# First attention: where keys and values are taken from PSUM, and where key blocks and guarded values are made

## The edit

The moments and the normalization of the first four tiles come first on VectorE. After them stand `wq_lo` and the bias additions of keys and values, which free `psS` and `psP`, and TensorE goes on after these. The high key blocks are made after group 0 of the queries, the low ones after group 1, and the guarded values after group 2; TensorE waits for all that before the first scores only. The mask `v_is_number` moves from `qT` to `a_pT`, as `qT` is now being written while the mask is in use. VectorE's loop over the four groups of the first batch is written out; the second batch keeps its loop. The matrix products are the same.

```diff
@@ -144,7 +144,7 @@
         a_rd = [sb(f"a_rd{u}", [P, HEADS]) for u in range(2)]
         bv_row = sb("bv_row", [CTX, DIM])
         v_f, v_guarded = [a_y[0:CTX, b, :] for b in range(BATCH)], [a_y[0:CTX, 2 + b, :] for b in range(BATCH)]
-        v_is_number = [qT[0:CTX, b, 0:DIM].bitcast(u32) for b in range(BATCH)]
+        v_is_number = [a_pT[0:CTX, 4 * b:4 * b + 4, :].rearrange("p h n -> p (h n)").bitcast(u32) for b in range(BATCH)]
         kT = a_p[0][:].rearrange("p h k -> p (h k)")[:, 0:KC * BATCH * CTX].rearrange("p (c n) -> p c n", c=KC)
         inner.close()
         inner = ExitStack()
@@ -623,8 +623,8 @@
                     for c in range(KC):
                         last = pe.matmul(psP[0:CTX, b, :], ctxT[:, c, b * CTX:(b + 1) * CTX], wv_raw[:, c, :], start=c == 0, stop=c == KC - 1)
                 last.then_inc(S["kv_made"], 1)
+                pe.wait_ge(S["kv_made"], 2)
                 pe.wait_ge(S["w_split"], 1)
-                pe.wait_ge(S["kv_ready"], 1)
 
                 def queries(b, g):
                     pe.wait_ge(S["a_h"], 4 * g + (b * HALF + 4))
@@ -670,6 +670,8 @@
                         pe.wait_ge(S["a_zfree"], 2 * HALF + 2)
                     with pe.Fori(0, QUADS) as g:
                         queries(b, g)
+                    if b == 0:
+                        pe.wait_ge(S["kv_ready"], 1)
                     scores(b, 0, 0)
 
                     def chunk(o, final):
@@ -1416,15 +1418,23 @@
                 steps.did(nc.vector.memset(v_all[0:CTX, :, :, HEAD_DIM:HEAD_DIM + 1], 1.0))
                 nc.vector.memset(a_pT[:], 0.0).then_inc(S["pT_clear"], 1)
                 dve.wait_ge(S["const"], 16 * len(CONSTS))
-                dve.wait_ge(S["kv_made"], 1)
-                steps.did(nc.vector.tensor_tensor(kT, psS[:, :, 0:BATCH * CTX], bk_col[:].unsqueeze(2).broadcast_to([P, KC, BATCH * CTX]), ALU.add))
-                for b in range(BATCH):
-                    steps.did(nc.vector.tensor_tensor(v_f[b], psP[0:CTX, b, :], bv_row[:], ALU.add))
-                    steps.did(nc.vector.memset(v_guarded[b], 0.0))
-                steps.settle()
-                for b in range(BATCH):
-                    steps.did(nc.vector.tensor_tensor(v_is_number[b], v_f[b], v_f[b], ALU.is_equal))
-                for part in (0, 1):
+                nc.vector.memset(wait_sink[:], 0.0).then_inc(S["a_zfree"], 2)
+                dve.wait_ge(S["a_zfree"], 2)
+                nc.vector.memset(wait_sink[:], 0.0).then_inc(S["a_x1"], 4)
+
+                def keys_values_out():
+                    dve.wait_ge(S["kv_made"], 1)
+                    steps.did(nc.vector.tensor_tensor(kT, psS[:, :, 0:BATCH * CTX], bk_col[:].unsqueeze(2).broadcast_to([P, KC, BATCH * CTX]), ALU.add))
+                    for b in range(BATCH):
+                        steps.did(nc.vector.tensor_tensor(v_f[b], psP[0:CTX, b, :], bv_row[:], ALU.add))
+                    steps.settle()
+                    nc.vector.memset(wait_sink[:], 0.0).then_inc(S["kv_made"], 1)
+
+                def query_weights_low():
+                    dve.wait_ge(S["w_hi"], 1)
+                    nc.vector.tensor_tensor(wq_lo[:], w_raw[:, :, 0:DIM], wq_hi[:].bitcast(f32), ALU.subtract).then_inc(S["w_split"], 1)
+
+                def key_blocks(part):
                     for j in range(GROUP):
                         r = slice(j * HEAD_DIM, (j + 1) * HEAD_DIM)
                         for b in range(BATCH):
@@ -1435,22 +1445,20 @@
                             else:
                                 steps.did(nc.vector.tensor_tensor(kbd_lo[at], src, kbd_hi[at].bitcast(f32), ALU.subtract))
                     steps.settle()
+
+                def values_guarded():
                     for b in range(BATCH):
-                        if part == 0:
-                            steps.did(nc.vector.copy_predicated(v_guarded[b], v_is_number[b], v_f[b]))
-                steps.settle()
-                for b in range(BATCH):
-                    steps.did(nc.vector.tensor_copy(v_all[0:CTX, b, :, 0:HEAD_DIM], v_guarded[b].rearrange("p (h d) -> p h d", h=HEADS)))
-                steps.settle()
-                dve.wait_ge(S["w_hi"], 1)
-                nc.vector.tensor_tensor(wq_lo[:], w_raw[:, :, 0:DIM], wq_hi[:].bitcast(f32), ALU.subtract).then_inc(S["w_split"], 1)
-                steps.did(nc.vector.memset(a_mx[0][:], 0.0))
-                nc.vector.memset(a_mx[1][:], 0.0).then_inc(S["kv_ready"], 1)
-                nc.vector.memset(wait_sink[:], 0.0).then_inc(S["a_zfree"], 2)
-                dve.wait_ge(S["a_zfree"], 2)
-                nc.vector.memset(wait_sink[:], 0.0).then_inc(S["a_x1"], 4)
-
-                def queries(b, g):
+                        steps.did(nc.vector.memset(v_guarded[b], 0.0))
+                        steps.did(nc.vector.tensor_tensor(v_is_number[b], v_f[b], v_f[b], ALU.is_equal))
+                    steps.settle()
+                    for b in range(BATCH):
+                        steps.did(nc.vector.copy_predicated(v_guarded[b], v_is_number[b], v_f[b]))
+                    steps.settle()
+                    for b in range(BATCH):
+                        steps.did(nc.vector.tensor_copy(v_all[0:CTX, b, :, 0:HEAD_DIM], v_guarded[b].rearrange("p (h d) -> p h d", h=HEADS)))
+                    steps.settle()
+
+                def queries(b, g, between=None):
                     for m in range(4):
                         steps.did(nc.vector.bn_stats(a_st[:, m, :], X[:, 4 * g + m, :]))
                     steps.settle()
@@ -1463,6 +1471,8 @@
                         t = 4 * g + m
                         last = dve_normalize(a_z[:, m, :], X[:, t, :], a_mv[:, m, 0:1], a_norm[:, t:t + 1] if isinstance(t, int) else a_norm[:, bass.ds(t, 1)])
                     last.then_inc(S["a_h"], 4)
+                    if between:
+                        between()
                     for m in range(4):
                         dve.wait_ge(S["a_hhi"], 4 * g + (b * HALF + m + 1))
                         at = (slice(None), slice(None), slice(m * P, (m + 1) * P))
@@ -1514,16 +1524,32 @@
                     for a in tiles:
                         dve_normalize(a_y[:, a, :], a_y[:, a, :], a_mv2[:, a, 0:1], a_rs2[:, a, 1:2]).then_inc(S["a_yn"], 1)
 
+                def first_weights():
+                    query_weights_low()
+                    keys_values_out()
+
                 for b in range(BATCH):
-                    for g in range(QUADS - 1):
-                        dve.wait_ge(S[f"tiles_in{g}"], 16 * (b + 1))
-                    with dve.Fori(0, QUADS - 1) as g:
-                        steps.loop(g, 4)
-                        queries(b, g)
-                    steps.end(QUADS - 1)
-                    steps.loop(0, 0)
-                    dve.wait_ge(S[f"tiles_in{QUADS - 1}"], 16 * (b + 1))
-                    queries(b, QUADS - 1)
+                    if b == 0:
+                        dve.wait_ge(S["const"], 16 * len(CONSTS))
+                        for g in range(QUADS):
+                            dve.wait_ge(S[f"tiles_in{g}"], 16)
+                            queries(0, g, first_weights if g == 0 else None)
+                            if g < 2:
+                                key_blocks(g)
+                            if g == 2:
+                                values_guarded()
+                                steps.did(nc.vector.memset(a_mx[0][:], 0.0))
+                                nc.vector.memset(a_mx[1][:], 0.0).then_inc(S["kv_ready"], 1)
+                    else:
+                        for g in range(QUADS - 1):
+                            dve.wait_ge(S[f"tiles_in{g}"], 16 * (b + 1))
+                        with dve.Fori(0, QUADS - 1) as g:
+                            steps.loop(g, 4)
+                            queries(b, g)
+                        steps.end(QUADS - 1)
+                        steps.loop(0, 0)
+                        dve.wait_ge(S[f"tiles_in{QUADS - 1}"], 16 * (b + 1))
+                        queries(b, QUADS - 1)
                     maxima(b, 0, 0)
 
                     def chunk(o, first, final):
```

## The program it belongs to

```python
x = x + _L0_xattn_ref(ctx_1024, _layernorm(x), Wq, bq, Wk, bk, Wv, bv, gamma, beta)
x = x + _L0_ffn_ref(_layernorm(x), ...)          # attention and mixture of experts
x = x + _L1_xattn_ref(_layernorm(x), ctx_1024, ...)
x = x + _L1_ffn_ref(_layernorm(x), ...)          # tree

def _L0_xattn_ref(encoded, decoded, Wq, bq, Wk, bk, Wv, bv, gamma, beta):
    q = decoded @ Wq.T + bq                      # to (B, 16, Sq, 32)
    k = encoded @ Wk.T + bk                      # to (B, 16, 77, 32)
    v = encoded @ Wv.T + bv
    qk = einsum('bhqd,bhkd->bhqk', q, k)
    attn = softmax(where(isnan(qk), -inf, qk))
    attn = where(isnan(attn), 0.0, attn)
    v = where(isnan(v), 0.0, v)
    z = einsum('bhqk,bhkd->bhqd', attn, v)
    return layernorm(z + decoded) * gamma + beta
```

## Where the time went without the edit

| | before |
|---|---|
| time, median of 3 runs (lowest to highest) | 2922.48 us (2919.21 to 2924.15) |
| time of the profiled execution | 2924.78 us |
| its span in the profile | 2922.8 us |
| TensorE matmul busy | 2541.8 us (87%) |
| VectorE busy | 1381.8 us (47%) |
| ScalarE busy | 938.9 us (32%) |
| GpSimd busy | 664.6 us (23%) |
| TensorE busy tenths, first ten of 40 slices (73 us each) | 4887778656 |
| granted TensorE clock, the same slices | 8888878766 |

### Its profile

How to read it: one execution, slowest core, us unless ns; L and a number is a source line. 1 busy time by engine, 2 the same in 40 slices (tenths; PEclk the granted TensorE clock), 3 DMA queues, 4 the chain that set the end, 5 groups by cost and what they waited for, 6 DMA issues and landing times. The chain is left out here.

```text
span 2922.8 us, 37176 instructions
## 1 busy us (share of the span) xinstructions
PE 2541.8 (87%) x13866; PEld 1570.0 (54%) x13866; DVE 1381.8 (47%) x2470; ACT 938.9 (32%) x1366; POOL 664.6 (23%) x739
## 2 busy tenths in 40 slices
PE   4887778656886499999999999979868999999999
PEld 3787678545554356656656656655323444444444
DVE  5356446454776244444444444254574434444343
ACT  1333333333321333434434434143232222222222
POOL 0145215544433222222232222110230000000000
PEclk8888878766887699999999999989989999999999
DMA  4002000112201344443543443231340000000000
GB/s 151 0 15 72 29 15 0 58 46 71 87 30 58 142 119 100 137 118 98 158 100 105 142 106 98 79 116 62 126 173 1 29 30 20 10 29 30 29 15 15
DMA packets 75391, 206.02 MB, mean 70 GB/s; under 512 B 16283, under 2 KB 16667, under 8 KB 69146
## 3 DMA queue, kind: packets, MB, share of 16 engines
q1 hardware_dynamic: 55322, 168.87, 16.1%
q0 software_dynamic: 19968, 35.77, 6.2%
HBM read 152.07 MB, written 58.87 MB: 72 GB/s over the span
## 5 line engine op out<-in xcount | busy, mean ns | idle before, releaser
L368 PE MATMUL psP<-m_xT_hi,w_hi 128*128 128x320 f16 x1024 | 307.4, 300 | 1.6 <-DVE m_xT_lo L1755 1.6
L369 PE MATMUL psP<-m_xT_hi,w_lo 128*128 128x320 f16 x1024 | 307.4, 300 | 0.0
L370 PE MATMUL psP<-m_xT_lo,w_hi 128*128 128x320 f16 x1024 | 307.4, 300 | 0.0
L1378 ACT ACTIVATE e_act<-psP,bin_col 128x512 f32<-128x512 f32 x128 | 88.0, 687 | 503.1 <-DVE e_dec L2016 278.5
L368 PE MATMUL psS<-w_hi,m_hT_hi 128*128 128x512 f16 x640 | 242.9, 380 | 0.0
L370 PE MATMUL psS<-w_lo,m_hT_hi 128*128 128x512 f16 x640 | 242.9, 380 | 0.0
L369 PE MATMUL psS<-w_hi,m_hT_lo 128*128 128x512 f16 x640 | 242.9, 380 | 0.0
L1763 DVE SCALAR_TENSOR_TENSOR w_lo<-w_raw,w_hi 128x512 f16<-128x512 f32 x128 | 88.6, 692 | 264.7 <-ACT w_hi L1256 264.7
L368 PE MATMUL psP<-e_xT_hi,win_hi 128*128 128x512 f16 x512 | 196.3, 383 | 6.5 <-issue 6.3
L368 PE MATMUL psS<-wout_hi,e_mT_hi 128*128 128x512 f16 x512 | 195.1, 381 | 4.9 <-DVE e_mT_lo L2025 4.9
L1245 ACT ACTIVATE m_act<-psP 128x640 f32<-128x640 f32 x128 | 90.0, 703 | 340.2 <-PE psP L370 340.2
(11 more groups left out here) (388 smaller groups left out, 5249.0 us busy)
## 6 DMA issues: line engine op xcount, KB each, us to landing
w_raw<-in_L_ffn_moe_w_dram SPq DMA_DIRECT2D x32, 2048.0 KB, 8.1
d_X<-resid SPq DMA_DIRECT2D x16, 1024.0 KB, 5.6
X<-in_x_dram SPq DMA_DIRECT2D x8, 1024.0 KB, 12.2
ln2rows<-b_l SPq DMA_DIRECT2D x32, 256.0 KB, 2.0
resid<-X SPq DMA_DIRECT2D x32, 256.0 KB, 2.8
x<-d_X SPq DMA_DIRECT2D x32, 256.0 KB, 2.0
e_x<-x SPq DMA_DIRECT2D x8, 1024.0 KB, 5.3
out_dram<-e_x SPq DMA_DIRECT2D x8, 1024.0 KB, 4.2
```

The source lines that it names most:

```text
L368: pe.matmul(out, lhs_hi, rhs_hi, start=first, stop=False)
L369: pe.matmul(out, lhs_lo, rhs_hi, start=False, stop=False)
L370: return pe.matmul(out, lhs_hi, rhs_lo, start=False, stop=last)
L1378: nc.scalar.activation(e_act[c % 2][:], bankU(c), ACT.Silu, bias=bin_col[:, c:c + 1], scale=UNSCALE).then_inc(S["e_act"], 1)
```

## Forecast, written ahead of the run

The prediction took VectorE to bound the kernel where the change acts; transposes 17.8 us earlier and about 0.4 from the clock, 18.2 off 2922.5, gave 2904.3, forecast as 2904 us, range 2897 to 2912.

## Measured

Faster: a run takes 0.59% less time than it did.

| | before | after |
|---|---|---|
| time, median (lowest to highest) | 2922.97 us (2919.21 to 2925.0) | 2905.29 us (2902.35 to 2908.51) |
| runs | 6 | 6 |
| span of the profiled execution | 2922.8 us | 2900.7 us |

The ratio after to before is 0.9941, 95% interval 0.9929 to 0.9953: 17.7 us less by the medians. The profiled execution after is among the quickest of its six runs (2902.64 us), so the 22.1 us between the two spans are more than the change brings as a rule; the medians are to be read.

The account below looks back on a forecast made before the run.

Parts of the forecast that it names:

- its path: At the kernel's start: VectorE is the bound, everything later hangs on the first transposes, and what they gain reaches the end.
- its slack: Queries' groups: about 10 us of moved work, pieces of at most about 4.5, hides in 4.8 us, later some 6.
- the clock term: First 16 transposes: TensorE idles only 4 us, so its clock should stay up, worth about 0.4 us.
- the moment at which TensorE ends keys and values: Before the first transposes: TensorE finishes keys and values at 28.65 us, about when `a_z` is ready, near 28.0.
- The transposes start at 32.6 us: First transposes: tiles land at about 21.2, VectorE is through the additions at 32.5; the start comes 17.8 us earlier.
- The gain could shrink to 10 us: Load at the start: first tiles land only when the whole queue drains at 28.8 us, leaving about 10.
- The way to no gain: Attention, 150 to 300 us: clock about 0.7, not 0.8, returns some 16 us; guard sticks out 2 to 3; within 0.2%: 0.05.

## Looking back

### Why the prediction was right

The main cause of the measured 17.7 us: TensorE's first query transposes start 17.4 us earlier (33.03 in place of 50.42 us), because VectorE made the first tiles' norm and the low weights under TensorE's own products and put some 10 us of key blocks and guard off into waits that it had anyway. Two kernels with one part each show it: with the norm first alone the kernel took 2917.1 us (transposes at 45.06), with blocks and guard put off alone 2911.5 us (39.76), against 2923.3 before and 2905.3 with both. The prediction added up a gain of 18.2 us; its path and its slack held, while the size of the clock term and the moment at which TensorE ends keys and values did not.

- *VectorE bounds the start, and what the first transposes gain reaches the end.* It held. Over four kernels and one in which TensorE was held up until 68.05 us, 35.0 us between the earliest and the latest transposes gave 33.3 us of time. Kernel by kernel, the change of the start and the change of the time differ by up to 2.3 us.
- *The transposes start at 32.6 us, a gain of 17.8.* 33.03 was measured, but by parts that nearly cancel, which is luck. Wq landed at 19.48 us in place of 18.26 and so the tiles at 22.22, not 21.2 (behind Wq they took 2.74 us, as counted). From there to the normed rows it took 6.34 us in place of 6.8 (the items of the sum give 6.5, it went on with 6.8), from these to the end of the additions 4.09 in place of 4.5, and from there to TensorE's start 0.38 in place of 0.1. The landing differs from execution to execution: the first product started between 15.5 and 17.2 us in seven profiles, whatever the kernel.
- *TensorE ends about when the first rows are normed, so VectorE alone sets when the additions begin.* This step missed. The prediction kept TensorE's end of the kernel before, 28.65 us, and had VectorE begin the additions some 1.6 us later. In the trace TensorE started later, ended at 30.44, and VectorE began at 30.67: the low weights elsewhere would have gained 0.2 us at most. Not tried was to release the transposes by the key addition alone (done at 31.47); they write `psS`, which it frees, and waited for the value additions (32.65) too.
- *The clock stays up over an idleness of 4 us, worth 0.4 us.* This step is the weakest. In the profiled execution the idleness was 2.59 us, because TensorE had ended late, which is luck; the transposes took 1.97 us, and from the first to the second group's transposes the kernel after took 14.95 us at a granted clock of 1.00, before 15.90 at 0.91, so 0.95 us. But the kernel with all three pieces behind group 0, which is the same up to these transposes, idled 3.33 us, its transposes took 3.04 at a granted clock of 0.62, and the same stretch without the wait at its end took 17.07 us. And with 44 additional products in the gap of the kernel before, the transposes ran at full clock (1.91 us) and the stretch took 16.49. So in single executions the term lay between 0.95 us of gain and 1.2 of loss; the 17.4 us of the start do not rest on it.
- *Three pieces of about 10 us hide in 4.8 to 6 us of slack each, the last one narrowly.* They took 2.25, 3.53 and 4.4 us (69.48 to 73.86), about 10.2 us, and TensorE waited for none. What was left of the slack was 2.6, 2.9 and 2.0 us (rows ready at 45.34, 62.16 and 80.13; transposes at 47.98, 65.04 and 82.08). With all three behind group 0, TensorE waited 4.13 us and the median was 3.4 us higher.
- *The gain could shrink to 10 us if the first tiles landed only with the whole queue, at 28.8 us.* They landed by 22.22 us, and at 22.63 and 22.43 in two further kernels with the norm in front, while the queue was busy until about 29.
- *The way to no gain: a clock of 0.7 in place of 0.8 in the attention gives it all back.* It did not happen: over 150 us of the attention the granted clock was 0.80 before and 0.81 after. The gain was 18.1 us at the first maxima, 19.1 us at the end of this attention (the last maxima at 528.6 and 509.5 us) and 22.1 when the experts' rows are first read, in one pair of executions. The medians differ by 17.7, so the excess is taken here for the spread of single executions. With 19 additional products in the gap of the kernel before, which left 5.5 us of idleness in place of 21.8, the time stayed where it was (ratio 0.9995, 0.9986 to 1.0004): the idleness as such is at most a small part of the gain.

The Trainium skill, "TensorE: Matmul & The Clock Gate", in "Part 1: The HAM clock gate", lists two levels for an idle and a busy array, 1.2 and 2.4 GHz. The traces agree: the same 16 transposes took 3.67 us at a granted clock of 0.50 and 1.91 us at 1.00.

### What to carry to other kernels

Where one engine waits at a hand-over, list what the other does between the last input and the release, and split it in three: what needs no result of the waiting engine goes in front, what frees the shared buffers goes next, and what is needed only later goes into the waits behind, one piece for each wait and none longer than its wait. Here the gain was then the work taken off the chain, nearly one for one (35.0 us of start gave 33.3 of time), and it could be summed from the rows. A dummy load put in to test an idle gap must be measured for its length first: 44 products counted at 19 us took 37.9.

### What the runs showed of the hardware

How fast the 16 transposes ran after an idle TensorE did not follow the length of the idleness smoothly. Idle time before, time of the transposes and granted clock in them, each from one profiled execution:

| idle before | 0 | 2.59 | 3.33 | 4.13 | 5.47 | 8.46 | 15.20 | 21.77 |
|---|---|---|---|---|---|---|---|---|
| 16 transposes | 1.91 | 1.97 | 3.04 | 3.60 | 3.67 | 3.68 | 3.67 | 3.38 |
| granted clock | 1.00 | 1.00 | 0.62 | 0.53 | 0.50 | 0.50 | 0.50 | 0.56 |

After 2.59 us the transposes were still at full clock, and after 21.77 us they were no slower than after 5.47. But a wait as short as the first of these is not free everywhere: in the same kernel TensorE waited 2.63 us behind the second group's transposes, and the seven products that followed ran at a granted clock of 0.50 (52.52 to 55.60 us). The kernel before does the same (70.86 to 73.90 us, 0.51), so this is no part of the gain. What follows the first transposes was not the same either: from the first to the second transposes the kernel with the norm first alone took 17.99 us at a mean granted clock of 0.75 after 15.2 us of idleness, the kernel before 15.90 at 0.91 after 21.8. Busy time per stretch, the kernel with the norm first alone:

```profile
45.06:63.05 17.99, 16.50 (x64) 13.68 (x65) 7.43 (x17) 5.90 (x7) 1.21 (x2) 0.75 0.38 147
```

The same view, the kernel before:

```profile
50.42:66.32 15.90, 14.37 (x64) 12.22 (x65) 7.34 (x17) 5.85 (x7) 1.21 (x2) 0.91 0.07 28
```

The transposes and the 48 products are the same in both, so at a hand-over like this one some 2 us of difference lie in the clock alone. A float32 product of 77 rows by 512 columns took 0.86 us at a granted clock of 1.00 and left two records in the trace, while the products by Wq, 128 rows by 512 columns in the format fp32r, ran from start to start in 0.23 us at the same clock.
